# Attention B on eight cores: GpSimd takes other blocks of squares and two half angles, ScalarE joins roots and arctangents over two pairs

## What was changed

GpSimd's early blocks of squares are 2944 columns wide and no longer 3072, and the last two are 4096 and 3072 wide and no longer 4096 and 2048. The half angles of tiles 0 and 1 leave VectorE: GpSimd multiplies the arctangent by -2/pi and adds the sign tile, read as fp8, and the logarithm of these tiles has a scale of pi where it had 2. From the second head on the roots of pairs 0 and 1, 2 and 3, 4 and 5 are one instruction each, with the wait of the later pair; arctangents are joined over two pairs in every head.

```diff
@@ -45,6 +45,7 @@
 POWER = -3.2
 PAIRS = NT // 2
 BY_PE = (5, 7, 9, 11, 13)
+BY_POOL = (0, 1)
 RING = 5
 ONE8, TWO8 = 0x38, 0x40
 
@@ -1639,12 +1640,15 @@
             runs = [tiles for p in range(PAIRS) for tiles in [[i for i in (2 * p, 2 * p + 1) if i not in BY_PE]] if tiles]
             run_of = {i: r for r, tiles in enumerate(runs) for i in tiles}
             run_after = {p: [r for r, tiles in enumerate(runs) if tiles[0] // 2 == p] for p in range(PAIRS)}
-            n_runs, n_bank_parts = len(runs), len(bank_parts)
-            beside_clips, pair_cols = 3 * T // 2, 2 * T
+            pool_runs = [r for r, tiles in enumerate(runs) if tiles[0] in BY_POOL]
+            dve_runs = [r for r in range(len(runs)) if r not in pool_runs]
+            n_runs, n_dve_runs, n_bank_parts = len(runs), len(dve_runs), len(bank_parts)
+            beside_clips, pair_cols = 23 * P, 2 * T
             early = [(k * beside_clips, (k + 1) * beside_clips) for k in range(PAIRS)]
             by_pool = (NT - 1) * T
             squares = early + [(c, min(c + pair_cols, by_pool)) for c in range(PAIRS * beside_clips, by_pool, pair_cols)]
             squares_of = [next(k + 1 for k, (_, c1) in enumerate(squares) if c1 >= min((p + 1) * pair_cols, by_pool)) for p in range(PAIRS)]
+            root_groups = [(0, 1), (2, 3), (4, 5), (6,), (7,)]
             with ExitStack() as ctx:
                 def sem(name):
                     return ctx.enter_context(nc.semaphore("ab_" + name))
@@ -1671,6 +1675,7 @@
                 squared, self_squared = sem("squared"), sem("self_squared")
                 rooted, arctaned = sem("rooted"), sem("arctaned")
                 halved, part_ready = sem("halved"), sem("part_ready")
+                pool_halved, turned_round = sem("pool_halved"), sem("turned_round")
                 logged, part_logged = sem("logged"), sem("part_logged")
                 f_ready = sem("f_ready")
                 scale_steps, scaled, pv_done = sem("scale_steps"), sem("scaled"), sem("pv_done")
@@ -1868,7 +1873,7 @@
                                 tangents(h, p)
                                 if p == 0 and h > 0:
                                     normalise(h - 1)
-                            for run in range(n_runs):
+                            for run in dve_runs:
                                 half_angles(h, run)
                             for p in range(PAIRS):
                                 scale_values(h, p)
@@ -1886,34 +1891,56 @@
                         link = Linked(pool, cleared)
                         link(nc.gpsimd.memset(ks[1][K1:K1 + 32, :], -1.0))
                         link(nc.gpsimd.memset(qs[1][K1:K1 + 32, :], 1.0))
+
+                        def pool_half_angle(head, i):
+
+                            pool.wait_ge(arctaned, head * PAIRS + i // 2 + 1)
+                            nc.gpsimd.tensor_scalar(f[:, i, :], f[:, i, :], -2.0 / float(np.pi), None, ALU.mult).then_inc(turned_round, 1)
+
+                            pool.wait_ge(turned_round, head * len(BY_POOL) + BY_POOL.index(i) + 1)
+                            nc.gpsimd.tensor_tensor(f[:, i, :], f[:, i, :], neg8[:, i, :], ALU.add).then_inc(pool_halved, 1)
+
+                        for i in BY_POOL:
+                            pool_half_angle(0, i)
                         for h in range(1, H):
                             for k, (c0, c1) in enumerate(squares):
 
                                 pool.wait_ge(neg_ready, h * NT + 2 * min(k + 1, PAIRS))
                                 cols = flat(0, NT - 1)[:, c0:c1]
                                 nc.gpsimd.tensor_tensor(cols, cols, cols, ALU.mult).then_inc(squared, 1)
+                            for i in BY_POOL:
+                                pool_half_angle(h, i)
 
                     @block.scalar
                     def _(act):
-                        def root_pair(head, p):
-                            pair = flat(2 * p, 2 * p + 1)
-                            rest = pair if head == 0 else f[:, NT - 1, :] if p == PAIRS - 1 else None
+                        def root_pairs(head, pairs):
+                            tiles = flat(2 * pairs[0], 2 * pairs[-1] + 1)
+                            rest = tiles if head == 0 else f[:, NT - 1, :] if pairs[-1] == PAIRS - 1 else None
                             if rest is not None:
 
-                                act.wait_ge(neg_ready, head * NT + 2 * p + 2)
+                                act.wait_ge(neg_ready, head * NT + 2 * pairs[-1] + 2)
                                 nc.scalar.activation(rest, rest, ACT.Square).then_inc(self_squared, 1)
 
-                                act.wait_ge(self_squared, p + 1 if head == 0 else PAIRS + head)
+                                act.wait_ge(self_squared, pairs[-1] + 1 if head == 0 else PAIRS + head)
                             if head > 0:
 
-                                act.wait_ge(squared, (head - 1) * len(squares) + squares_of[p])
-                            nc.scalar.activation(pair, pair, ACT.Abs_reciprocal_sqrt, bias=1.0, scale=-1.0).then_inc(rooted, 1)
+                                act.wait_ge(squared, (head - 1) * len(squares) + squares_of[pairs[-1]])
+                            nc.scalar.activation(tiles, tiles, ACT.Abs_reciprocal_sqrt, bias=1.0, scale=-1.0).then_inc(rooted, len(pairs))
+
+                        def arctangents(head, pairs):
+
+                            act.wait_ge(c_taken, number(head, "numerators", (pairs[-1] + 1) * per_pair))
+                            tiles = flat(2 * pairs[0], 2 * pairs[-1] + 1)
+                            nc.scalar.activation(tiles, tiles, ACT.Arctan).then_inc(arctaned, len(pairs))
 
                         def log_run(head, run):
                             tiles = flat(runs[run][0], runs[run][-1])
 
-                            act.wait_ge(halved, head * n_runs + run + 1)
-                            nc.scalar.activation(tiles, tiles, ACT.Ln, bias=1.0, scale=2.0).then_inc(logged, 1)
+                            if run in pool_runs:
+                                act.wait_ge(pool_halved, head * len(BY_POOL) + 2 * pool_runs.index(run) + 2)
+                            else:
+                                act.wait_ge(halved, head * n_dve_runs + dve_runs.index(run) + 1)
+                            nc.scalar.activation(tiles, tiles, ACT.Ln, bias=1.0, scale=float(np.pi) if run in pool_runs else 2.0).then_inc(logged, 1)
 
                         def log_part(head, k):
                             if k >= n_bank_parts:
@@ -1934,12 +1961,10 @@
                                                  accum_out=ncol[:, i:i + 1]).then_inc(f_ready, 1)
 
                         for h in range(H):
-                            for p in range(PAIRS):
-                                root_pair(h, p)
-                            for p in range(PAIRS):
-
-                                act.wait_ge(c_taken, number(h, "numerators", (p + 1) * per_pair))
-                                nc.scalar.activation(flat(2 * p, 2 * p + 1), flat(2 * p, 2 * p + 1), ACT.Arctan).then_inc(arctaned, 1)
+                            for pairs in [(p,) for p in range(PAIRS)] if h == 0 else root_groups:
+                                root_pairs(h, pairs)
+                            for p in range(0, PAIRS, 2):
+                                arctangents(h, (p, p + 1))
                             nc.scalar.preload_act_table_set("natural_log_exp_and_others")
                             for run in run_after[0]:
                                 log_run(h, run)
```

## The computation

```python
def _L0_attn_b_ref(x, w_qkv, b_qkv, w_out, b_out):
    ...
    q = _l2norm(to_heads(q))
    k = _l2norm(to_heads(k))
    v = to_heads(v)
    cos = jnp.einsum('bhsd,bhtd->bhst', q, k)
    g_dist = jnp.arccos(jnp.clip(cos, -1.0 + EPS, 1.0 - EPS)) * SPHERE_RADIUS
    attn_score = (1.0 + g_dist / BANDWIDTH ** 0.5) ** (-D_INTRINSIC - ALPHA)   # ** -3.2
    n_r = jnp.sum(attn_score, axis=-1)
    n_c = jnp.sum(attn_score, axis=-2)
    k_tilde = (n_r ** (-A))[..., :, None] * attn_score * (n_c ** (-A))[..., None, :]
    probs = k_tilde / jnp.maximum(jnp.sum(k_tilde, axis=-1, keepdims=True), 1e-12)
    out = jnp.einsum('bhst,bhtd->bhsd', probs, v)
    ...
```

## Where the time went without the edit

| what | value |
|---|---|
| time, median of 3 | 2924.91 us (2924.74 to 2937.46) |
| span of the profiled execution, slowest core | 2941.2 us |
| spans of all cores in it | 2895.1 to 2941.2 us |
| ScalarE (ACT) busy in the whole span | 2371.8 us, 81% |
| VectorE (DVE) busy | 2569.6 us, 87% |
| TensorE (PE) busy | 2212.1 us, 75% |
| GpSimd (POOL) busy | 940.2 us, 32% |
| ACT idle before the roots (L1910), all heads | 22.6 us, 21.7 of it for POOL's squares |

### One profiled run, no edit

How to read it: one execution, slowest core, us unless ns; L and a number is a source line. 1 busy time by engine, 2 the same in 40 slices (tenths; PEclk the granted TensorE clock), 3 DMA queues, 4 the chain that set the end, 5 groups by cost and what they waited for, 6 DMA issues and landing times. The chain is left out here.

```text
span 2941.2 us, 29503 instructions; the slowest of 8 cores (2895.1 to 2941.2 us)
## 1 busy us (share of the span) xinstructions
PE 2212.1 (75%) x10276; PEld 776.8 (26%) x10276; DVE 2569.6 (87%) x3526; ACT 2371.8 (81%) x2074; POOL 940.2 (32%) x560
## 2 busy tenths in 40 slices
PE   6899998799957878667786686766667676676846
PEld 3222222445412222222222122222222222222213
DVE  5888887456679999999999999999999999999943
ACT  1576776411268999999999999999999999999991
POOL 1122223100110715336253352624427254261500
PEclk8798999788757878778778778888888888788887
DMA  2000000100110000000000000000000000000001
GB/s 85 21 17 16 15 15 10 46 1 22 43 43 11 1 11 1 11 11 0 11 1 11 11 1 11 1 11 11 1 11 1 11 5 7 11 1 0 1 1 42
DMA packets 28592, 39.68 MB, mean 13 GB/s; under 512 B 5965, under 2 KB 23501, under 8 KB 28445
## 3 DMA queue, kind: packets, MB, share of 16 engines
q1 hardware_dynamic: 28301, 37.69, 4.7%
q10 hardware_dynamic: 144, 0.10, 0.0%
HBM read 27.62 MB, written 9.96 MB: 13 GB/s over the span
## 5 line engine op out<-in xcount | busy, mean ns | idle before, releaser
L1894 POOL TENSOR_TENSOR ab_f<-ab_f 128x3072 f32<-128x3072 f32 (+2 forms) x150 | 794.7, 5307 | 1147.4 <-DVE ab_neg L1813 1147.4
L1807 DVE TENSOR_SCALAR ab_f<-ab_psC 128x1024 f32<-128x1024 f32 (+1 forms) x614 | 598.6, 1033 | 36.3 <-PE ab_psC L1725 20.6
L1823 DVE TENSOR_TENSOR ab_f<-ab_psC,ab_f 128x1024 f32<-128x1024 f32 (+1 forms) x615 | 590.7, 1033 | 4.7 <-PE ab_psC L1729 3.0
L1754 PE MATMUL ab_psX<-ab_f,ab_per_right 128*128 128x512 f32 x640 | 371.3, 664 | 292.0 <-ACT ab_f L1924 291.8
L1725 PE MATMUL ab_psC<-ab_qs,ab_ks 97*128 97x512 bf16 (+1 forms) x1024 | 413.3, 443 | 145.1 <-DVE ab_f L1807 101.9
L1725 PE MATMUL ab_psC<-X 97*128 97x512 bf16 (+1 forms) x1024 | 404.6, 434 | 121.1 <-DVE ab_f L1807 93.5
L1933 ACT ACTIVATE ab_f<-ab_f 128x2048 f32<-128x2048 f32 x256 | 491.1, 1919 | 1.0
L1910 ACT ACTIVATE ab_f<-ab_f 128x4096 f32<-128x4096 f32 x128 | 454.8, 3608 | 22.6 <-POOL ab_f L1894 21.7
L1942 ACT ACTIVATE ab_f<-ab_f 128x4096 f32<-128x4096 f32 x128 | 450.8, 3603 | 1.0 <-DVE ab_f L1823 0.8
L1729 PE MATMUL ab_psC<-ab_neg,ab_two 128*128 128x512 fp8e4 x1024 | 424.7, 415 | 0.0
L646 ACT ACTIVATE aa_pt<-aa_ps 128x512 f32<-128x512 f32 (+3 forms) x640 | 301.7, 541 | 126.4 <-PE aa_ps L673 123.9
(11 more groups left out here) (222 smaller groups left out, 2074.8 us busy)
## 6 DMA issues: line engine op xcount, KB each, us to landing
f_ew<-in_expert_w SPq DMA_DIRECT2D x4, 1024.0 KB
parts_b_q<-pb_part SPq DMA_DIRECT2D x24, 128.0 KB
parts_b_k<-pb_part SPq DMA_DIRECT2D x24, 128.0 KB
aa_q<-parts_a_q SPq DMA_DIRECT2D x31, 96.0 KB
aa_k<-parts_a_k SPq DMA_DIRECT2D x31, 96.0 KB
X<-in_x SPq DMA_DIRECT2D x4, 512.0 KB, 6.8
parts_a_q<-pa_part SPq DMA_DIRECT2D x24, 64.0 KB, 1.9
parts_a_k<-pa_part SPq DMA_DIRECT2D x24, 64.0 KB, 1.9
```

The costliest lines, as they stand in the source:

```text
L1754: nc.tensor.matmul(psX[k % 2][:], per_right[:], f[:, i, c:c + BANK], start=True, stop=False)
L1807: last = nc.vector.tensor_scalar(place_of(n)[:, a:b, :], cosine, CLIP, -CLIP, ALU.min, ALU.max)
L1823: last = nc.vector.tensor_tensor(place_of(n)[:, a:b, :], numerator, place_of(n)[:, a:b, :], ALU.mult)
L1894: nc.gpsimd.tensor_tensor(cols, cols, cols, ALU.mult).then_inc(squared, 1)
```

## Forecast, written ahead of the run

The prediction took ScalarE to set the 124.8 us of a head in Attention B. Its terms, 6.8 - 1.2 - 0.45 - 0.4 = 4.7 us in each of 15 heads, made 70 us more: 2995 us, range 2968 to 3012.

## Timing with the edit

Slower: a run takes 2.9% more time than it did.

The changed kernel takes 3018.84 us (median of 4, 3000.92 to 3041.37) against 2931.18 us for the kernel before in the runs beside it: ratio 1.029, 95% interval 1.020 to 1.038, about 88 us more. The runs of the kernel before spread over 20 us and those of the changed one over 40 us, since cores of one die are now and then 1 to 2% longer at a lower clock, and every ratio in this document leaves out the runs in which that was most marked. In the two profiled executions the median span of the other die went from 2899.7 to 2986.6 us.

The account below looks back on a forecast made before the run.

Parts of the forecast that it names:

- The main cause: ScalarE's joined root of pairs 4 and 5 waits for the ninth block, idle about 8 us; root 6 starts 6.8 us late.
- end before the first logarithm asks for them: GpSimd's four half-angle steps, some 3.5 us each at the squares' pace, finish before ScalarE's first logarithm needs them.
- The last sign of VectorE comes earlier: Signs running into shorter squares lose about 0.2 us each, so VectorE's last sign comes about 1.2 us earlier.
- Joined arctangents: On ScalarE, joining the arctangents saves four starts of about 0.11 us, counted as 0.45 us a head.
- smaller waits for TensorE: ScalarE may lose 0.4 us of waits for TensorE in each head.
- VectorE waits for ScalarE's powers anyway: VectorE loses a 4.4 us half angle, but then waits for ScalarE's powers anyway.
- The stated way to the other side: VectorE is the real limit; its relief gives 1.5 us a head, about 2902 us; faster by over 0.5%: 0.06.

## Looking back

### Why the prediction named the right cause and fell short on the size

The forecast was 2995 us, 70 us more than the 2924.91 us of the kernel before, with 2968 to 3012 as its range; 3018.84 us were measured, 88 us more than the 2931.18 us of the kernel before in the runs beside it. The direction was right, and so was the mechanism that carried most of it. The growth is 18 us above the forecast, mainly because GpSimd's half angles, priced at nothing for ScalarE, made it wait. The remaining 6 us of the miss are scatter: the kernel before itself was that much slower in the second set of runs. Two of the four runs of the changed kernel, 3000.92 and 3004.06 us, lie inside the range, and two, 3033.61 and 3041.37 us, above it.

- *The main cause.* The forecast said that eight blocks of 2944 columns end at 23552, short of the 24576 that pairs 4 and 5 need, so their joined root waits for a 4096-column block more. That is what happened: ScalarE waited 7.66 us there (8 forecast), and the part of a head between its table loads for roots and for arctangents (the root phase) went from 33.0 to 38.9 us. With the narrow blocks as the only change a head took 128.36 us instead of 124.80, and the kernel 1.025 times as long (1.019 to 1.032); with the half angles put back on VectorE, so that only the width and the joining were left, 129.69 us. Added in this order, the loss of 6.0 us a head (124.80 to 130.82 us) is 3.6 us from the width, 1.3 us more when roots and arctangents are joined as well, and 1.1 us from the half angles on GpSimd.
- *The step that failed: "end before the first logarithm asks for them".* GpSimd's four half-angle steps were priced at the squares' pace, 3.5 us each or 14 us, so they were to be done well before ScalarE's first logarithm and to cost it nothing. They took 5.36, 6.15, 7.40 and 4.00 us and ran from 2096.22 to 2119.28, 23.1 us, past the end of the table load for the logarithms (2116.91 + 1.28 = 2118.19). ScalarE's first logarithm waited 1.12 us for the last one; with the half angles back on VectorE the power phase, from that table load to the end of the head, was 1.12 us shorter (61.68 against 62.80 us). Over 15 heads that is 17 us of the 18 that the growth lies above the forecast.
- *The last sign of VectorE comes earlier.* This term was over-sized: forecast 1.2 us, measured 0.84. The block behind the last sign begins 11.60 us after the table load before (2011.23 - 1999.63) and 10.76 us after it in the changed kernel (2059.65 - 2048.89). Shorter squares do free VectorE as forecast, and its pairs come every 7.32 us instead of 7.53.
- *Joined arctangents* gave 0.38 us a head (0.45 forecast). The power phase without the wait for GpSimd was 0.64 us shorter than before (0.4 forecast as smaller waits for TensorE); ScalarE's waits for TensorE's parts went from 21.1 to 4.5 us in the whole trace.
- *"VectorE waits for ScalarE's powers anyway"* held in the changed kernel, but only with help from the first fault. VectorE's half angles ran beside GpSimd's and took 32.3 us instead of 24.1, though one was taken away. ScalarE's late roots gave VectorE time: it began its half angles 19.0 us before the table load for the logarithms (2116.91 - 2097.92) and was through 13.2 us after it; before, it began 13.4 us ahead of it and was through 10.6 us after. The stretched half angles show when the root's wait goes: with blocks of 3072 put back the root phase was 33.0 us again, but VectorE was through only 15.2 us after the table load, the powers took 67.6 us and the head 129.7. With the half angles put back as well it was 124.4 us. So two faults lie over each other. Together with the joining either of them makes the head 4.9 us longer than before, and both make it 6.0 us longer; repairing one brings 1.1 us.
- *The stated way to the other side*, VectorE as the limit that the change relieves, did not come: neither part of the change that was tried without the narrow blocks made the kernel faster by an amount clear of the noise. The half angles on GpSimd alone gave 0.997 (0.994 to 1.000) of the time before, the joining alone 0.998 (0.993 to 1.002).

Forecast by phases: roots +5.6, arctangents -0.45, powers -0.4, together +4.7 us a head; measured +5.92, -0.38, +0.48, together +6.0 us.

The half angles on GpSimd are harmless alone and costly with the joining, and the traces suggest that the start makes the difference. With single arctangents GpSimd began 10.56 us after its last square; with joined ones and blocks of 3072 it began 13.99 us after it, about 3.5 us later, so more of its steps fell beside VectorE's half angles, which took 28.5 us instead of 24.5. Joined roots shift the rest of the schedule as well. The two joinings were not tried apart with blocks of 3072, so this cause is not shown.

### What to carry to other kernels

When one engine works in blocks and another consumes in pairs, write down for every consumer which block covers its last column, above all for the blocks behind the last release: 128 columns less in each of eight blocks cost nothing on the engine that made them and 3.6 us a head on the one that waited. A joined instruction takes over the latest wait of its parts: here each joining saved about 0.1 us of a start, and the joined roots, with the narrow blocks, cost 1.7 us a head.

Before one limit is repaired, ask what lies right behind it: here undoing either fault alone brought 1.1 us of the 6.0, which looks as if that fault hardly mattered, and undoing both brought 6.4. Undo them one by one and together.

### What the runs showed of the hardware that was not expected

VectorE and GpSimd held each other up where VectorE read two operands from SBUF, the on-chip memory. Four of VectorE's half angles in the changed kernel's timeline:

```profile
2097.92 6.21 DVE L1836 SCALAR_TENSOR_TENSOR ab_f<-ab_neg,ab_f 128x4096 f32<-128x4096 uint8 x1
...
2104.05 5.92 DVE L1836 SCALAR_TENSOR_TENSOR ab_f<-ab_neg,ab_f 128x2048 f32<-128x2048 uint8 x1
...
2109.90 5.71 DVE L1836 SCALAR_TENSOR_TENSOR ab_f<-ab_neg,ab_f 128x2048 f32<-128x2048 uint8 x1
...
2115.53 5.90 DVE L1836 SCALAR_TENSOR_TENSOR ab_f<-ab_neg,ab_f 128x2048 f32<-128x2048 uint8 x1
```

In the kernel before, with GpSimd idle, they took 4.41 us for 4096 columns and 2.28 us for 2048. GpSimd's four steps, multiplication and addition for each of two tiles, ran from 2096.22 to 2101.58, 2101.67 to 2107.82, 2107.80 to 2115.20 and 2115.28 to 2119.28. The half angle of 2104.05 begins while the first addition runs and ends at 2109.97, 2.15 us after it, which is about its own time; the multiplication begun at 2107.80 takes 7.40 us where the first took 5.36, about 2 us more. That looks like taking turns. The tangents, which read one operand from PSUM, the memory that TensorE writes, did not suffer: the 34 in a row took 32.15 us in both kernels, and again with the half angles on GpSimd alone, where 11.7 us of GpSimd's steps ran beside them.

The Trainium skill, SBUF — State Buffer, section "SBUF: two separate sides", says that the two engines share one pair of ports under an exclusive lock, which a VectorE operation with two SBUF inputs also takes against a GpSimd operation that reads SBUF, and that whichever starts first keeps it for the whole instruction. The trace agrees for the half angles begun at 2104.05 and 2115.53, each of which ends 2.15 us after a GpSimd step (2107.82 and 2119.28). It does not agree for the other two: the one begun at 2109.90 ends at 2115.61, only 0.41 us after the step that ends at 2115.20, and the one of 4096 columns begun at 2097.92 is done 2.55 us after the step that ends at 2101.58, not 4.41. So VectorE was slowed in each of the four, but not always for the whole of GpSimd's step; spans on GpSimd are rough. The signs, a VectorE operation with one input from SBUF, took 2.66 us where they ran into a square of 3072 columns and 2.45 us where they ran into one of 2944, against 2.29 us without.

GpSimd's multiplication by a constant, with one input, was not cheaper than its square of the same width: 5.36 us for 2048 columns beside tangents, where the squares' pace gives 3.5 us. Begun beside VectorE's half angles it took 7.40 us in the changed kernel and 9.54 us with blocks of 3072 put back.
